# Twelve images of a fused attention kernel: a loop over pairs of images, or the images written out

## The edit

On SyncE, TensorE, ScalarE and VectorE, the loop over pairs is replaced by a Python loop that writes the twelve steps out. The instructions that compute, their order and their waits stay; every value waited for and every address becomes a constant. GpSimd's program was written out already.

```diff
-        def pair(i):
-
-            return Step(2 * i + 1, 1, i), Step(2 * i + 2, 0, i + 1)
...
-            with sp.Fori(0, (B - 4) // 2) as i:
-                for s in pair(i):
-                    step(s, NCH)
+            for b in range(1, B - 3):
+                step(fixed(b), NCH)
...
-            with pe.Fori(0, (B - 4) // 2) as i:
-                for s in pair(i):
-                    step(s)
+            for b in range(1, B - 3):
+                step(fixed(b))
```

More of the change, by code:

```diff
@@ L799, in _ @@
             step(fixed(0))
-            with act.Fori(0, (B - 4) // 2) as i:
-                for s in pair(i):
-                    step(s)
+            for b in range(1, B - 3):
+                step(fixed(b))
             step(fixed(B - 3))
@@ L1134, in _ @@
             step(fixed(0))
-            with dve.Fori(0, (B - 4) // 2) as i:
-                for s in pair(i):
-                    step(s)
+            for b in range(1, B - 3):
+                step(fixed(b))
             step(fixed(B - 3))
```

## The program it belongs to

```python
x_ = x.reshape(B, C, Hd, DOWN, Wd, DOWN).mean(axis=(3, 5))
qk = conv1x1(x_, qk_w, qk_b).reshape(B, 2, nh, hd, Hd * Wd)
q, k = (qk[:, 0], qk[:, 1])
q = q / jnp.maximum(jnp.linalg.norm(q, axis=-1, keepdims=True), EPS)
k = k / jnp.maximum(jnp.linalg.norm(k, axis=-1, keepdims=True), EPS)
attn = jnp.einsum('bhdn,bhen->bhde', q, k) * temperature[None]
attn = jax.nn.softmax(attn, axis=-1)
out = jnp.einsum('bhde,bhen->bhdn', attn, v).reshape(B, C, H, W)
return conv1x1(out, proj_w, proj_b)
...
x = x + _L0_conv_ref(_gn(x), ...)
```

## Baseline

| | before |
|---|---|
| median of 3 runs | 1433.73 us (1429.61 to 1434.29) |
| the profiled execution's own time | 1433.67 us |
| its span | 1431.9 us, 23289 instructions |
| busy share of the span: TensorE matmul | 93% |
| VectorE, ScalarE, GpSimd | 75%, 61%, 15% |
| mean granted TensorE clock | 0.981 of full speed |
| instructions fetched by DMA | 1.18 MB and 0.58 MB on two queues |

### Profiler output for the unedited kernel

One profiled execution on the slowest core, in us unless ns is written; L12 is line 12 of the kernel. 1 busy time (PEld: TensorE's weight loads), 2 busy tenths in 40 slices (PEclk: granted clock), 3 DMA queues, 4 the chain that ended last, 5 costly groups with the idle time before them and its releaser, 6 DMA issues.

```text
span 1431.9 us, 23289 instructions
## 1 busy us (share of the span) xinstructions
PE 1334.8 (93%) x7275; PEld 1140.9 (80%) x7275; DVE 1072.0 (75%) x2286; ACT 873.5 (61%) x1385; POOL 208.4 (15%) x140
## 2 busy tenths in 40 slices
PE   5569999999999999999999999999999999999999
PEld 4557888888788878888788887888888888888887
DVE  7687777788777788777778777778777778776642
ACT  6446565657657576675656656575665656656454
POOL 2110110211111121111112111121111112111000
PEclk9769999999999999999999999999999999999999
DMA  9123354454534445353444534445453444533223
GB/s 341 51 71 119 125 172 138 133 170 140 179 125 144 152 148 171 123 175 116 147 157 140 181 128 147 157 141 166 124 163 125 154 148 141 182 127 118 74 102 126
DMA packets 109759, 205.49 MB, mean 144 GB/s; under 512 B 10032, under 2 KB 11184, under 8 KB 109616
## 3 DMA queue, kind: packets, MB, share of 16 engines
q1 hardware_dynamic: 109616, 203.73, 44.1%
HBM read 103.03 MB, written 100.66 MB: 142 GB/s over the span
## 4 chain that ended last, share of the span: by engine, by line
PE 74%; DVE 9%; issue 7%; DMA 6%; ACT 3%; SPq 0%; DVEq 0%; ACTq 0%
PE main L380 15%; PE main L382 14%; PE main L381 14%; DMA y<-staged 6%; DVE pooled L856 4%; PE bank_f L430 3%; PE bank_f L503 3%; PE bank_c L380 2%; PE gram_a L444 2%; PE bank_c L382 2%; PE bank_c L381 2%; PE bank_d L380 2%; PE bank_d L381 2%; PE bank_d L382 2%; PE bank_d L503 1%
## 5 line engine op out<-in xcount | busy, mean ns | idle before, releaser
L380 PE MATMUL main<-x_hi,m_hi 128*128 128x512 f32 x1152 | 471.1, 409 | 5.5 <-issue 4.5
L652 ACT ACTIVATE staged<-main,small 128x512 f32<-128x512 f32 x384 | 263.4, 686 | 348.5 <-PE main L382 318.8
L382 PE MATMUL main<-x_hi,m_lo 128*128 128x512 f32 x1152 | 450.5, 391 | 0.0
L381 PE MATMUL main<-x_lo,m_hi 128*128 128x512 f32 x1152 | 450.2, 391 | 0.0
L842 DVE SCALAR_TENSOR_TENSOR x_lo<-xs,small,x_hi 128x1536 fp32r<-128x1536 f32 x128 | 240.2, 1876 | 109.7 <-ACT x_hi L643 109.7
L369 POOL TENSOR_TENSOR pooled_sum<-pooled_sum,pooled 128x384 f32<-128x384 f32 x112 | 178.2, 1591 | 819.1 <-DVE pooled L872 819.1
L856 DVE TENSOR_REDUCE pooled<-xs 128x384 f32<-128x1536 f32 x128 | 223.4, 1746 | 41.9 <-DMA xs<-x 34.7
L382 PEld LDWEIGHTS main<-x_hi,m_lo 128*128 128x128 f32 x1152 | 216.4, 188 | 48.0
L380 PEld LDWEIGHTS main<-x_hi,m_hi 128*128 128x128 f32 x1152 | 217.3, 189 | 46.8 <-issue 6.5
L381 PEld LDWEIGHTS main<-x_lo,m_hi 128*128 128x128 f32 x1152 | 217.5, 189 | 39.1
L643 ACT ACTIVATE x_hi<-xs,small 128x1536 fp32r<-128x1536 f32 x128 | 201.4, 1573 | 0.0
(11 more groups left out here) (196 smaller groups left out, 2130.0 us busy)
## 6 DMA issues: line engine op xcount, KB each, us to landing
xs<-x SPq DMA_DIRECT2D x128, 768.0 KB, 5.6
y<-staged SPq DMA_DIRECT2D x384, 256.0 KB, 3.8
xs<-L_conv_qk_w SPq DMA_DIRECT2D x1, 1152.0 KB, 14.7
xs<-L_conv_v_w SPq DMA_DIRECT2D x1, 576.0 KB, 15.5
xs<-L_conv_proj_w SPq DMA_DIRECT2D x1, 576.0 KB, 10.9
small<-L_conv_temperature SPq DMA_DIRECT2D x4, 0.4 KB, 9.4
small<-L_conv_qk_b SPq DMA_DIRECT2D x2, 1.5 KB, 7.5
small<-L_conv_v_b SPq DMA_DIRECT2D x1, 1.5 KB, 5.6
```

Source lines behind the costliest of these rows:

```text
L380: nc.tensor.matmul(dst, lhs[0], rhs[0], start=start, stop=False, skip_group_check=skip)
L381: nc.tensor.matmul(dst, lhs[0], rhs[1], start=False, stop=False, skip_group_check=skip)
L382: return nc.tensor.matmul(dst, lhs[1], rhs[0], start=False, stop=stop, skip_group_check=skip)
L652: nc.scalar.activation(staged[:, u % STAGES, :], main_bank[u % 3][:, :], ACT.Identity, bias=bias[:, NT * s.parity + o:NT * s.parity + o + ...
```

## A guess before measuring

The prediction took TensorE to bound the kernel; 4 us from its jumps back plus 4 to 5 us from register work gave about 9 us saved, so 1425 us, with a range of 1414 to 1434.

## Measured

The edit saved 0.62% of the run time.

| | before | after |
|---|---|---|
| median, lowest and highest of 5 runs each | 1433.59 us (1428.71 to 1434.29) | 1422.63 us (1422.03 to 1427.11) |
| ratio of after to before, 95% interval | | 0.9938 (0.992 to 0.9957) |
| the profiled execution | 1433.67 us | 1422.03 us |
| its span | 1431.9 us, 23289 instructions | 1420.0 us, 20515 instructions |

The kernel is 0.62% faster: 8.9 us by the ratio (0.0062 x 1433.59), 11.0 by the two medians. The five runs before lie near 1429 or near 1434 us, and 28 further runs of that kernel, taken beside the experiments, fill the range from 1425.4 to 1435.9; one of the five after, 1427.11, stands apart from the other four. So a few microseconds of any single run are not the change's.

A forecast was written before the change was run, and what follows sets the result against it.

The forecast's parts named there:

- TensorE's jumps lose 0.8 us each, 4 us in all: At the end of a turn TensorE idles 0.62 us; about 0.8 us lost, five jumps back, 4 us in all.
- VectorE has slack, only TensorE's idle time counts: In a step TensorE is busy 82 of 85 us, VectorE 67, ScalarE 54; savings count only where TensorE idles.
- The work on registers costs at most 0.5 us a step, 4 to 5 us in all: Register work before waits, addresses: at most 0.5 us a step, 6 us for twelve, probably half real; counted 4 to 5.
- The lower clock is left alone: In steps 3 to 12 the mean clock of 0.99 explains some excess over 84.2 us, which the change leaves alone.
- The strongest way to the other side: Twelve written-out images fetched on four engines: TensorE waiting 1.5 us more a step, 18 less 9, 1443 us; slower chance 0.08.

## Review

### Why the prediction was right or wrong

The forecast was 1425 us with 9 us gained; 1422.63 us and 8.9 us by the ratio (11.0 by the medians) came out. Size and direction were right; two of the steps to them were not, and that their sum came out is luck.

**The main cause.** The gain is VectorE's five jumps back. At each one VectorE stood still for 1.44 us, and it stood just ahead of the pooling of a new image, on which TensorE waits for a small matmul. With the loop put back on VectorE alone the kernel took 1431.0 us, as the kernel with all four loops beside it (1430.2 us, ratio 1.0008 with an interval of 0.9994 to 1.0021). With the same loop on VectorE and as many jumps, but each jump moved to where VectorE is idle for 2.75 us anyway, it took 1422.6 us (ratio to before 0.9948), and no step stood out. In the trace with the loop on VectorE alone TensorE waits at that small matmul five times, 7.8 us in all; with everything written out, never. A kernel with loops on all engines but VectorE was not run.

**TensorE's jumps lose 0.8 us each, 4 us in all: wrong.** The 0.8 us are real as a gap in the timeline, but not as time lost. With the loop put back on TensorE alone the kernel took 1421.1 us (ratio 0.9942), no more than with everything written out: steps that ended in a jump took up to 85.3 us and the following ones 83.4, because TensorE's wait for VectorE before the third transposes shrank from about 1.6 us to 0.9. The gap on the busiest engine was priced at its face value, and what that engine waits for next was not asked. TensorE is busy 82 of 85 us in a step, but once in each step it still waits for VectorE, and in that wait its own delays of 0.8 us vanish.

**VectorE has slack, only TensorE's idle time counts: right, and read too narrowly.** It is true that only waits of TensorE count. But the profile of before had them: five waits of TensorE for VectorE's small reduction, 3.6 us in all, and five idle times of VectorE without a shown cause, 7.1 us in all. They were not put together. With TensorE itself 0.8 us late by its own jump, VectorE's 1.5 us showed as a wait of 0.3 to 1.0 us; with VectorE's jumps alone it was 1.5 to 1.7 us.

**The work on registers costs at most 0.5 us a step, 4 to 5 us in all: wrong.** With VectorE looping, the steps without a jump took 84.5 us, and written out 84.4. In a kernel with two turns of six steps the steps away from the jump and at full clock took mostly 84.3 to 84.5. The 0.5 us between a looped and a written-out step that the estimate came from is within the spread of steps of one kind (84.0 to 84.6 after). The term does not follow from its own working either: half of 12 x 0.5 us is 3 us, with which the sum would have been 7 us and not 9. Two wrong terms, 4 and 4 to 5 us, gave nearly the right sum by luck, because jumps on another engine cost about what they had claimed, 7 to 8 us.

**The lower clock is left alone: not borne out in the profiled executions.** Before, three steps of the loop had a mean granted clock of 0.98 and were 2 us longer, 5.9 us in all, of which TensorE's longer busy time is 4.6; after, none. They are the three in which ScalarE waited 2.5 to 3.1 us for a store to free a staging buffer, and TensorE in turn 2.1 to 2.6 us for VectorE, where the others had 1.4 to 1.7. That this is due to the loop is not shown: a kernel with the loops on SyncE and ScalarE alone had no such step among steps 1 to 13 of its trace, and took 1424.9 us, by the ratio 3.6 us more than everything written out, with intervals that overlap.

**The strongest way to the other side** was that twelve images as fresh instructions would have to be waited for. It did not come: TensorE's idle times without a shown cause before the transposes went from 16.4 us to 18.2, and no other grew. Fetching became less, not more. The rows of the two queues of instructions, in packets, MB and share, before and, behind them, after:

```profile
q8 instruction: 72, 1.18, 0.3%
q14 instruction: 71, 0.58, 0.1%
```

```profile
q8 instruction: 58, 0.95, 0.3%
q14 instruction: 43, 0.35, 0.1%
```

With the loop on TensorE alone the first queue is back at 72 packets, and with the loop on VectorE alone the second goes from 43 to 57. The Trainium skill, "Runtime: NRT & Kernel Launch", section "Instruction fetch mechanics", says that instructions are streamed in order, ahead of their use, and that a taken branch to a target outside what is held forces a fetch before execution goes on. The traces agree as far as they go: the loop on TensorE and the loop on VectorE each added 14 packets over five jumps, and VectorE stood still for 1.44 us at a jump (2.98 us at the moved place). That the fetch fills this idle time is not shown by itself.

### What to carry to other kernels

Price a loop's jump for each engine, at the place where it stands: find the idle times "for nothing that the profile shows" at the ends of turns, and follow what hangs on the next instruction. Where several engines loop over the same steps, the jump on a half-busy engine can cost more than the one on the busiest, because a delay of the busiest engine is often given back at its next wait. If a loop is wanted for its short code, cut it where each engine waits anyway: here a loop on VectorE alone, in six turns, cost nothing that shows once it was cut ahead of a wait of 2.75 us. The same cut with the other engines looping as well was not run.

### What the runs showed of the hardware that was not expected

- At a jump back TensorE was idle for 0.3 to 0.9 us before the next matmul (0.62 in the turn looked at first), and VectorE for 1.44 us at one place and 2.98 us at another. What makes the difference was not tried.
- Constant or computed at run time, the value that is waited for made no difference that can be seen in a step of 84.4 us.
- TensorE's clock fell from 2.4 to 1.2 GHz for a part of single steps in the midst of work by an engine busy for 93% of the span. In steps 1 to 13 this happened before at each of the three longest waits for VectorE (2.1, 2.6 and 2.5 us); after, with waits of up to 1.7 us, never; and with VectorE's low half later at three of thirteen waits. It fell about 1 us after the end of the first of these three waits, and about half a microsecond before the end of the second. But with the loop on VectorE alone it fell in two steps whose longest waits were 1.6 and 1.7 us, and waits of 2.0 us passed without it with the loop on TensorE alone and with the loops on SyncE and ScalarE. A step with it took 0.5 to about 2 us more than its like, in part because its wait was longer. Which waits bring it is open.

The busy times around the first of them before, in stretches of 5 us, with the wait of 2.06 us at 644.6 to 646.7 (in stretches of 1 us the granted clock is 0.79 from 647 to 648 and 0.50 or 0.51 from 648 to 651, the lower of the two levels):

```profile
640.00:645.00 5.00, 4.61 (x25) 3.64 (x23) 3.16 (x4) 4.50 (x8) 0.00 (x0) 1.00 0.62 168
645.00:650.00 5.00, 3.33 (x19) 3.36 (x20) 3.88 (x5) 2.29 (x3) 1.00 (x1) 0.76 0.40 153
650.00:655.00 5.00, 5.00 (x31) 4.54 (x31) 3.20 (x3) 3.10 (x4) 0.00 (x0) 0.90 0.57 184
```
